# Start of a fused attention and feed-forward layer on eight cores: order of the first loads, folds and query products, and the place of the first pair's copies

### Which function is being tuned?

```python
q = x @ Wq.T                       # 16 heads, 128 + 64 (rotary) columns each
ckv = x @ Wkva.T                   # 64 compressed + 64 rotary columns
kv = rms_norm(ckv[..., :64], w) @ Wkvb.T
scores = q_full @ k_full.T * 192 ** -0.5, causal
x = layernorm(x + (softmax(scores) @ v) @ Wo.T)
x = layernorm(x + (silu(x @ w_gate.T) * (x @ w_up.T)) @ w_down.T)
```

### Which lines change?

- The load of the first pair's query weights (448 KB) is issued first, then the input (256 KB), then the key weights (128 KB). Before it was key weights, input, query weights.
- TensorE folds pair 0 ahead of the keys, with 2 dummy matmuls between them in place of 5; the 9 and 5 dummies behind the keys are gone (31 dummies before the loop become 14). The queries of pair 0 and the fold of pair 2 move ahead of the transposes of the keys.
- The split of the input into high and low parts is done by halves: half 0 by ScalarE and VectorE, half 1 by GpSimd, each with its own semaphore. GpSimd makes the rotary parts of pair 0 first, ahead of the root for the key norm.
- On ScalarE and VectorE the parts of fold 0, then those of queries 0 and fold 2, move ahead accordingly. ScalarE copies the first pair's transposed probabilities before the exponentials of the second head of pair 1; VectorE before the reciprocals of that head, which move into the first round of the loop between two maxima.

```diff
+            load_a(0)
+            sp.dma_start(xt[:, :, :], xt_in).then_inc(xt_loaded, 16)
             sp.dma_start(wkvat[:, :, :], wkva).then_inc(wkva_loaded, 16)
-            sp.dma_start(xt[:, :, :], xt_in).then_inc(xt_loaded, 16)
-            for s in range(A_SLOTS):
+            for s in range(1, A_SLOTS):
                 load_a(s)
...
             def queries(s):
-                pe.wait_ge(xt_lo_ready, 1)
...
+                        if n == 0:
+                            pe.wait_ge(xt_lo_ready[c], 1)
...
-            keep_busy(5, t_ps[0])
+            fold_a(0)
+            keep_busy(2, t_ps[0])
+            pe.wait_ge(xt_loaded, 16)
             pe.wait_ge(wkva_loaded, 16)
-            pe.wait_ge(xt_loaded, 16)
...
             last.then_inc(ckv_done, 1)
-            keep_busy(9, t_ps[0])
-            fold_a(0)
-            keep_busy(5, t_ps[0])
+            queries(0)
             fold_a(1)
+            fold_a(2)
             pe.wait_ge(c_ready, 1)
...
             last.then_inc(kt_done, 1)
-            queries(0)
             queries(1)
-            fold_a(2)
             pe.wait_ge(kt_lo_ready, 1)
             scores(0)
...
             act.wait_ge(xt_loaded, 16)
-            copy(xt_hi[:, :, :], xt[:, :, :]).then_inc(xt_hi_ready, 1)
+            copy(xt_hi[:, 0, :], xt[:, 0, :]).then_inc(xt_hi_ready[0], 1)
+            fold_hi(0)
             act.wait_ge(ckv_done, 1)
...
-            fold_hi(0)
+            q_parts(0)
             fold_hi(1)
+            fold_hi(2)
             act.wait_ge(kt_done, 1)
...
-            q_parts(0)
             q_parts(1)
-            fold_hi(2)
...
-            for h in range(2):
-                exps(1, h)
+            exps(1, 0)
             b_high(0)
+            pt_copy(0)
+            exps(1, 1)
...
-            dve.wait_ge(xt_hi_ready, 1)
-            low(xt_lo[:, :, :], xt[:, :, :], xt_hi[:, :, :]).then_inc(xt_lo_ready, 1)
             dve.wait_ge(spread_done, 1)
             nc.vector.tensor_copy(spread[:, :], spread_ps[:, 0:ROW]).then_inc(spread_ready, 1)
+            dve.wait_ge(xt_hi_ready[0], 1)
+            low(xt_lo[:, 0, :], xt[:, 0, :], xt_hi[:, 0, :]).then_inc(xt_lo_ready[0], 1)
+            fold_lo(0)
...
-            fold_lo(0)
+            q_low(0)
             fold_lo(1)
+            fold_lo(2)
             dve.wait_ge(kt_hi_ready, 1)
             low(kt_lo[:, :], kt_ps[:, 0:S], kt_hi[:, :]).then_inc(kt_lo_ready, 1)
-            q_low(0)
+            maxima(0, 0)
             q_low(1)
-            fold_lo(2)
-            for h in range(2):
-                maxima(0, h)
+            maxima(0, 1)
...
-            for h in range(2):
-                row_reciprocals(1, h)
+            row_reciprocals(1, 0)
+            pt_copy(0)
             b_low(0)
...
                 if s + 2 < NP:
-                    for h in range(2):
-                        maxima(s + 2, h)
+                    maxima(s + 2, 0)
+                    if s == 0:
+                        row_reciprocals(1, 1)
+                    maxima(s + 2, 1)
...
+            rope_parts(0)
+            pool.wait_ge(xt_loaded, 16)
+            keep(xt_hi[:, 1, :], xt[:, 1, :]).then_inc(xt_hi_ready[1], 1)
+            pool.wait_ge(xt_hi_ready[1], 1)
+            low(xt_lo[:, 1, :], xt[:, 1, :], xt_hi[:, 1, :]).then_inc(xt_lo_ready[1], 1)
             pool.wait_ge(msq_ready, 1)
...
-            rope_parts(0)
             rope_parts(1)
```

More of the change, by code:

```diff
@@ L140, in layer @@
             sem(n) for n in ("ckv_done", "ckv_ready", "ssq_ready", "msq_ready", "rms_ready", "c_ready"))
-        kt_done, kt_hi_ready, kt_lo_ready, xt_hi_ready, xt_lo_ready = (
-            sem(n) for n in ("kt_done", "kt_hi_ready", "kt_lo_ready", "xt_hi_ready", "xt_lo_ready"))
+        kt_done, kt_hi_ready, kt_lo_ready = sem("kt_done"), sem("kt_hi_ready"), sem("kt_lo_ready")
+        xt_hi_ready, xt_lo_ready = ([sem(f"{n}{c}") for c in range(NC)] for n in ("xt_hi_ready", "xt_lo_ready"))
         a_done, a_hi_ready, a_lo_ready, pe_hi_ready, pe_lo_ready = (
@@ L555, in _ @@
             fold_hi(3)
-            for h in range(2):
-                exps(1, h)
+            exps(1, 0)
             b_high(0)
+            pt_copy(0)
+            exps(1, 1)
             for s in range(NP):
-                pt_copy(s)
                 if s >= 1:
+                    pt_copy(s)
                     o_high(s - 1)
@@ L713, in _ @@
                 maxima(1, h)
-            for h in range(2):
-                row_reciprocals(1, h)
+            row_reciprocals(1, 0)
+            pt_copy(0)
             b_low(0)
             for s in range(NP):
-                pt_copy(s)
+                if s >= 1:
+                    pt_copy(s)
                 if s >= NP - 3:
```

### Where does the old version spend its time?

One profiled execution on the slowest core, in us unless ns is written; L12 is line 12 of the kernel. 1 busy time (PEld: TensorE's weight loads), 2 busy tenths in 40 slices (PEclk: granted clock), 3 DMA queues, 4 the chain that ended last, 5 costly groups with the idle time before them and its releaser, 6 DMA issues.

```text
span 84.7 us, 1859 instructions; the slowest of 8 cores (83.8 to 84.7 us)
## 1 busy us (share of the span) xinstructions
PE 79.2 (94%) x641; PEld 73.1 (86%) x641; DVE 51.4 (61%) x187; ACT 42.5 (50%) x144; POOL 39.5 (47%) x76
## 2 busy tenths in 40 slices
PE   4999999999999999999999999999999999999900
PEld 4999999997987979989798876879999999998900
DVE  3432742837657967669678797423545579984460
ACT  4223145495689777968969868310102354551000
POOL 5000985061869184390701508972089999000220
PEclk9999999999999999999999999999999999999995
DMA  1979999999753805019150600061000000000011
GB/s 33 180 225 272 308 301 282 343 290 354 259 199 86 324 4 155 0 10 358 43 149 6 248 0 0 0 184 72 0 0 0 0 8 0 0 0 4 0 62 62
DMA packets 3755, 10.21 MB, mean 120 GB/s; under 512 B 417, under 2 KB 802, under 8 KB 3746
## 3 DMA queue, kind: packets, MB, share of 16 engines
q1 hardware_dynamic: 3744, 10.09, 37.8%
q10 hardware_dynamic: 2, 0.00, 0.0%
HBM read 9.83 MB, written 0.26 MB: 119 GB/s over the span
## 4 chain that ended last, share of the span: by engine, by line
PE 77%; ACT 9%; DVE 7%; issue 3%; POOLq 1%; POOL 1%
PE t_ps L267 7%; ACT prob L512 7%; PE t_ps L312 6%; PE a_ps L276 5%; PE o_ps L327 5%; PE b_ps L337 4%; PE q_ps L262 4%; PE q_ps L260 4%; PE q_ps L261 4%; PE s_ps L301 3%; PE s_ps L260 3%; PE s_ps L261 3%; PE s_ps L262 3%; PE t_ps L260 2%; PE t_ps L261 2%
## 5 line engine op out<-in xcount | busy, mean ns | idle before, releaser
L802 POOL TENSOR_SCALAR prob<-prob,rrow 128x128 f32<-128x128 f32 (+1 forms) x32 | 13.1, 425 | 21.1 <-DVE rrow L628 21.0
L512 ACT ACTIVATE prob<-prob,nmax 128x128 f32<-128x128 f32 (+1 forms) x32 | 14.2, 444 | 5.4 <-DVE nmax L621 5.4
L621 DVE CUSTOM_DVE_ANT_0 prob<-s_ps,mask 128x128 f32<-128x128 f32 (+1 forms) x32 | 9.6, 354 | 0.2
L790 POOL TENSOR_TENSOR ff_lo<-ff_raw,ff_hi 128x512 fp32r<-128x512 f32 x7 | 9.0, 1287 | 0.6
L267 PE MATMUL t_ps<-warm 128*128 128x256 f32 x34 | 7.4, 373 | 1.2 <-DVE warm L661 1.2
L821 POOL TENSOR_TENSOR rstd<-vareps,mhalf 128x1 f32<-128x1 f32 x4 | 2.2, 550 | 13.1 <-DVE vareps L652 13.1
L260 PE MATMUL q_ps<-xt_hi,a_hi 128*128 128x256 f32 x28 | 8.0, 287 | 0.0
L262 PE MATMUL q_ps<-xt_hi,a_lo 128*128 128x256 f32 x28 | 7.9, 283 | 0.0
L261 PE MATMUL q_ps<-xt_lo,a_hi 128*128 128x256 f32 x28 | 7.9, 283 | 0.0
L267 PEld LDWEIGHTS t_ps<-warm 128*128 128x128 f32 x34 | 6.4, 264 | 1.2 <-DVE warm L661 1.2
L276 PE MATMUL a_ps<-wa_raw 128*128 128x64 f32 x56 | 7.0, 268 | 0.0
(11 more groups left out here) (164 smaller groups left out, 241.2 us busy)
## 6 DMA issues: line engine op xcount, KB each, us to landing
wa_raw<-wa_dram SPq DMA_DIRECT2D x8, 448.0 KB, 6.7
ff_raw<-wff_dram SPq DMA_DIRECT2D x6, 512.0 KB, 4.3
wb_raw<-wb_dram SPq DMA_DIRECT2D x8, 320.0 KB, 4.0
xt<-xt_dram SPq DMA_DIRECT2D x1, 256.0 KB, 3.8
out_dram<-y SPq DMA_DIRECT2D x2, 128.0 KB, 1.7
wkvat<-wkva_dram SPq DMA_DIRECT2D x1, 128.0 KB, 2.4
line<-line_dram ACTq DMA_DIRECT2D x1, 0.8 KB
```

The lines of the kernel that those rows point to most:

```text
L512: last = nc.scalar.activation(prob[:, i, h, cols], prob[:, i, h, cols], ACT.Exp, bias=nmax[:, i, h, t:t + 1], scale=-1.0, accum_out=rowsum ...
L621: last = nc.vector.tensor_tensor_reduce(out=prob[:, i, h, cols], in0=s_ps[h][:, cols], in1=mask[:, (1 - t) * P:2 * P], scale=-SCALE, scala ...
L790: return nc.gpsimd.tensor_tensor(to, of, high.bitcast(F32), ALU.subtract)
L802: last = nc.gpsimd.tensor_scalar(prob[:, i, h, cols], prob[:, i, h, cols], rrow[:, i, h, t:t + 1], 1.0, ALU.mult, ALU.mult)
```

### How fast was the old version?

| what | value |
|---|---|
| time, median of 3 runs | 86.63 us (86.41 to 86.76) |
| time of the profiled execution | 86.52 us |
| its span, slowest core (all cores) | 84.7 us (83.8 to 84.7) |
| TensorE busy | 79.2 us, 94% of the span |
| VectorE busy | 51.4 us, 61% |
| ScalarE busy | 42.5 us, 50% |
| GpSimd busy | 39.5 us, 47% |
| TensorE share of the chain that ended last | 77% |
| ScalarE, VectorE shares of that chain | 9%, 7% |
| bytes by DMA | 10.21 MB, mean 120 GB/s |

### What happened to the run time?

Slower: a run takes 1.4% more time than it did.

| | before | after |
|---|---|---|
| time, median of 4 runs | 86.68 us (86.41 to 86.76) | 87.91 us (87.25 to 88.36) |
| ratio | | 1.0145, 95% interval 1.0111 to 1.0178 |
| time of the profiled execution | 86.52 us | 87.49 us |
| span, slowest core (all cores) | 84.7 us (83.8 to 84.7) | 85.7 us (83.2 to 85.7) |

The account below looks back on a forecast made before the run. TensorE was taken to bound the start: 1.71 us of dummies removed and 0.84 us of fold moved (2.55 us), less 0.8 us given back, net 1.7 us; less 0.2 us for new waits, forecast 85.1 us, range 84.3 to 86.6 us.

Parts of the forecast that it names:

- the clock's rise at about 7.5 us: TensorE's start: its clock goes from 1.2 to 2.4 GHz at about 7.5 us, read from dummies at 0.21 against 0.12 us.
- 1.71 us of dummies: TensorE behind the clock's rise: removed dummies of 1.07 + 0.64 us, counted as saved.
- 0.84 us of fold: Fold of pair 0 on TensorE, moved ahead of the clock's rise, where it should take about 1.7 us.
- at 8.3 us: End of the keys on TensorE, about 8.3 us instead of 7.5, giving back 0.8 us.
- a pause of 0.5 us between 4.7 and 5.2 us: TensorE before the fold of pair 0: idle from 4.7 to 5.2 us, or longer, waiting for the first weights.
- the strongest way to the other side: Idle TensorE raises its clock some 3 us later, costing about 1.6 us; 87.1 us with late landing; chance of slower 0.09.
- The rival: Same late-clock case at TensorE's start: work at half rate, 87.1 us with a late landing; chance of slower 0.09.
- The first weights were put at 5.2 us: First loads: 448 KB should land at about 5.2 us, from the input landing at 4.9 us behind 384 KB.
- the later softmax chain would follow the shift: ScalarE and VectorE chain, equal with TensorE only near 26 us, starts from the first scores and moves with them.
- this help: Copies on ScalarE and VectorE: made earlier, they help the values; no size given.
- 0.2 us for new waits: Later stages: 0.2 us taken off the gain for small new waits.

### Why was the prediction wrong?

**The main cause.** The change removed the dummies that filled TensorE while the first loads were under way. On five of eight cores, four of which then paused for their data, its clock rose from 1.2 to 2.4 GHz only at 10.4 to 13.1 us instead of 5.3 to 7.4 us; on two more it rose early and fell back to half at about 12 us, behind pauses of 0.5 to 1.1 us for the weights of pairs 1 and 2. The whole core waits for the queries and folds that run at half pace: on the slowest core twelve query matmuls take 0.21 us each in place of 0.12, and the keys 2.05 us in place of 0.95. A fold of the loop over pairs near 30 us starts at 30.43 us instead of 29.48 us, and the span is 1.0 us longer, so the loss is all made before it. With twelve dummies ahead of the first fold in place of two behind it, and all else of the change kept, the kernel took 85.37 us instead of 87.91, and the clock had risen by 7.4 us on every core. With nothing but five dummies taken from the kernel before, it took 87.8 us, a ratio of 1.0135 (1.0106 to 1.0165) against 1.0145 for the full change.

**The step that failed.** The forecast took the clock's rise at about 7.5 us as a given moment, which the new order of work leaves where it is, and booked 1.71 us of dummies behind it as saved and 0.84 us of fold as moved ahead of it. The rise is not a moment of the clock on the wall: it depends on what TensorE does before it, and in the changed kernel it came at 10.4 to 13.1 us on five cores. So the keys ended at 9.99 us on the slowest core instead of at 8.3 us, and the queries behind them ran at half pace. The forecast did see a pause of 0.5 us between 4.7 and 5.2 us, and it named this very mechanism as the strongest way to the other side, with a rise some 3 us later and 87.1 us, still 0.8 us under what was measured; it gave a slower kernel a chance of 0.09 and an unchanged one 0.11. The rival had the mechanism right, and the forecast gave it too little weight. Nothing in the profile spoke against it: on the slowest core TensorE had not paused once in the slow stretch of the kernel before, so no row showed that a pause would be harmless.

**Landing times were read from one core.** The first weights were put at 5.2 us for all cores. They came between 3.9 and 6.3 us, and the input, now behind them, between 4.7 and 7.5 us against 4.1 to 5.7 us before. The time is that of the slowest core, so the spread counts: a pause that one core's rows put at 0.5 us was 0 to 1.5 us by core, and four of the eight had one ahead of the fold. The same holds for the clock: cores of the kernel before rose between 5.3 and 7.4 us, and the forecast used the latest. The Trainium skill, "TensorE: Matmul & The Clock Gate", Part 1, says that the array starts at half rate, that activity lifts this, and that the moment varies because the monitor does not start with the kernel. The traces agree on the slow start and on the spread: all eight cores begin their dummies at 1.17 to 1.18 us, at 0.21 us each, and reach the fast pace 2.1 us apart. The reason that the page gives for the spread is shown by no run here.

**What was right.** The total, once the clock rises in time. The forecast of 85.1 us is near the 85.37 us (ratio 0.9861, 0.9841 to 0.9882) of the variant with twelve dummies and the 85.25 us (0.9834, 0.9801 to 0.9867) of the one with five put back. This is not a check of every term: with twelve dummies the keys end at 9.2 us on the slowest core, 0.9 us later than forecast, and yet the total is only 0.3 us above it. That the later softmax chain would follow the shift was right too: with twelve dummies ahead that fold near 30 us starts 1.1 us earlier than in the kernel before. The copies of the first pair, moved alone, gave 0.3 us (86.25 us, ratio 0.9963, 0.995 to 0.9975): they take away a wait of 0.3 us near 26 us. The forecast had named this help without a size and had taken off 0.2 us for new waits.

**Rivals that fell.** Four narrow f32 matmuls of 64 columns in place of the five dummies, with no pause, took 86.83 us (ratio 1.0031, 1.0013 to 1.005), and the clock rose by 7.1 us on all cores; the narrow form of the fold is not the cause by itself. The order of loads and work is not either, since the variants that keep it are faster than the kernel before.

**What stays open.** That the missing dummies make the loss is shown; that the pauses alone make it is not. Core 2 of the changed kernel shows no pause between its matmuls, only 0.25 us ahead of a weight load, and yet rose at 10.7 us, while core 0 waited 0.49 us at the same weight load and rose at 6.0 us. Core 1 rose 7.2 us behind its pause, with no other in between, where the kernel before with five dummies taken out rose 4.1 to 4.2 us behind its own. And the two cores with the longest pauses, 0.95 and 1.51 us, rose before the two with the shorter ones. A short pause and the narrow fold together may be enough where each alone is not. This was not isolated. How the loss divides between the late first rise and the second fall was not measured apart either; the twelve dummies removed both in the execution that was profiled.

### What carries over to other kernels?

Dummy matmuls at the start are not idle time to be reclaimed: as long as the clock has not risen, fill each wait for a load, going by the core where it lands last, and only then take out the dummies behind the rise. Read landing times and the moment of the rise on all cores, as the slowest one decides. If a schedule is right only when the clock keeps its course, price the case in which it doesn't with the same care as the main sum.

### What did the runs show of the hardware?

- Five dummies taken out of the kernel before: on two cores that paused 0.80 and 0.88 us in the slow stretch the clock of TensorE rose at 9.6 and 9.8 us, where no core of the kernel before rose later than 7.4 us. On two other cores, pauses of 0.79 and 1.28 us did no harm; the clock was up by the end of them. On a fifth a pause of 0.19 us ahead of the rise did none either (6.8 us).
- The clock can be lost again after a rise: behind pauses of 0.51 and 1.14 us, with 1.1 us of work between them, it went to half for over 3 us, and so it did behind 1.07 and 0.63 us on another core of the changed kernel. With five dummies put back, one pause of 1.37 us did it too. Pauses of 0.76 and 0.19 us, and single ones of 0.91 us, left it up.
- The column of the granted clock shows 1.00 in the first stretches, though the pace there is that of 1.2 GHz (0.21 us for 256 columns); only a fall behind the first rise appears in it (0.50). In the first microseconds the level is read from the pace.
- The first load of 448 KB, with 384 KB more and the weights of the next pairs queued behind it, landed at 3.9 to 6.3 us on eight cores that load at once, 2.4 us apart.
